# Routing in the first feed forward: VectorE's steps split into one part per pair, list steps at every pair, batches routed at other pairs

**Profile.** One profiled execution on the slowest core, in us unless ns is written; L12 is line 12 of the kernel. 1 busy time (PEld: TensorE's weight loads), 2 busy tenths in 40 slices (PEclk: granted clock), 3 DMA queues, 4 the chain that ended last, 5 costly groups with the idle time before them and its releaser, 6 DMA issues.

```text
span 1739.5 us, 38521 instructions
## 1 busy us (share of the span) xinstructions
PE 1404.7 (81%) x9699; PEld 1136.8 (65%) x9699; DVE 1064.2 (61%) x4392; ACT 1026.0 (59%) x3147; POOL 1113.0 (64%) x1171
## 2 busy tenths in 40 slices
PE   1148889889997999999999999999377777777737
PEld 0137788888985666676666667676166766666735
DVE  4436646654554789888989888888533333333325
ACT  0036666657775777777777777777144555555520
POOL 5777756673760547676767675643757777777750
PEclk9999999999998999999999999999688898989869
DMA  9967767777886312121212121111254444444438
GB/s 375 387 214 243 243 212 235 247 218 212 250 250 207 110 35 65 60 65 57 63 60 65 56 62 53 53 41 41 71 164 134 137 135 133 141 141 132 130 115 361
DMA packets 211057, 259.58 MB, mean 149 GB/s; under 512 B 32288, under 2 KB 171680, under 8 KB 208288
## 3 DMA queue, kind: packets, MB, share of 16 engines
q1 hardware_dynamic: 167696, 166.85, 30.6%
q0 software_dynamic: 43008, 90.25, 15.8%
q10 hardware_dynamic: 144, 0.03, 0.0%
HBM read 126.45 MB, written 130.55 MB: 148 GB/s over the span
## 4 chain that ended last, share of the span: by engine, by line
PE 24%; DVE 17%; issue 9%; DMA 8%; POOL 7%; ACT 2%; SPq 1%; DVEq 0%; POOLq 0%; ACTq 0%
DMA y_rows<-ys,e_index 6%; POOL y_rows L1354 6%; PE bank L796 5%; PE bank L784 4%; PE bank L806 4%; PE bank L817 4%; DVE neg_max L992 4%; DVE prob L1002 3%; PE bank L777 2%; DMA parts<-y_rows 2%; POOL placed_rows L211 2%; PE bank L826 2%; DVE e_match L1402 1%; PE bank L386 1%; DVE rows_of L592 1%
## 5 line engine op out<-in xcount | busy, mean ns | idle before, releaser
L1354 POOL DMA_INDIRECT y_rows<-ys,e_index x320 | 310.1, 969 | 111.6 <-issue 70.7
L211 POOL DMA_INDIRECT placed_rows<-xr,index x256 | 259.7, 1015 | 117.5 <-issue 73.7
L211 POOL DMA_INDIRECT placed_group<-xr,index x256 | 247.4, 966 | 111.7 <-issue 75.0
L901 ACT ACTIVATE prob<-bank,neg_max 128x256 f32<-128x256 f32 x512 | 237.5, 473 | 30.7 <-DVE neg_max L992 29.6
L405 DVE SCALAR_TENSOR_TENSOR z_e_h<-bank,z_xg,z_e_silu 128x96 f32<-128x96 f32 x448 | 121.4, 312 | 197.9 <-ACT z_e_silu L397 182.3
L386 PE MATMUL bank<-expert_s,z_e_xT 128*128 x896 | 192.1, 338 | 12.6 <-ACT z_e_xT L377 5.9
L992 DVE TENSOR_REDUCE neg_max<-bank 128x2 f32<-128x512 f32 x256 | 174.5, 683 | 26.1 <-PE bank L796 26.0
L724 POOL DMA_INDIRECT rows_of<-y_group,index_y x160 | 153.8, 961 | 46.9 <-issue 46.0
L1002 DVE TENSOR_SCALAR prob<-prob,row_inv 128x256 f32<-128x256 f32 x512 | 168.5, 371 | 9.0
L909 ACT ACTIVATE probT<-bank 128x512 f32<-128x512 f32 x256 | 153.7, 600 | 30.1 <-PE bank L806 15.1
L1402 DVE SCALAR_TENSOR_TENSOR e_match<-xg,match 128x8 f32<-128x8 f32 x320 | 54.1, 224 | 187.7 <-DMA y_rows<-ys,e_index 178.6
(11 more groups left out here) (246 smaller groups left out, 3236.7 us busy)
## 6 DMA issues: line engine op xcount, KB each, us to landing
z_xg<-placed_group SPq DMA_DIRECT2D x448, 96.0 KB
xg<-placed_rows SPq DMA_DIRECT2D x320, 104.0 KB
y_group<-z_ys SPq DMA_DIRECT2D x112, 256.0 KB
placed_group<-zeros SPq DMA_DIRECT2D x3, 6144.0 KB
parts<-y_rows SPq DMA_DIRECT2D x16, 1024.0 KB, 20.7
expert_s<-in_expert_w SPq DMA_DIRECT2D x4, 2560.0 KB
placed_rows<-zeros SPq DMA_DIRECT2D x1, 6656.0 KB, 26.5
y_rows<-ys,e_index POOLq DMA_INDIRECT x320
```

What stands on the lines that cost most here:

```text
L211: self.nc.gpsimd.indirect_dma_start(out=table, out_offset=bass.IndirectOffsetOnAxis(ap=self.index[:, r, s, k:k + 1], axis=0), in_=self.xr[ ...
L901: last = nc.scalar.activation(prob[:, h % PROB_SLOTS, qt, :], score_ps(h)[:, qt * SEQ:(qt + 1) * SEQ], ACT.Exp, bias=neg_max[:, h, qt:qt + ...
L1354: nc.gpsimd.indirect_dma_start(out=y_rows, out_offset=bass.IndirectOffsetOnAxis(ap=e_index[:, c // IDX_GROUP % IDX_SLOTS, c % IDX_GROUP:c ...
```

**Old kernel.**

| what | value |
|---|---|
| median of 3 runs | 1739.78 us (1738.52 to 1740.91) |
| the profiled execution's own time | 1741.27 us |
| its span in the profile | 1739.5 us |
| PE busy | 1404.7 us (81%) |
| DVE busy | 1064.2 us (61%) |
| ACT busy | 1026.0 us (59%) |
| POOL busy | 1113.0 us (64%) |
| mean granted clock of TensorE | 0.946 |

**Computes.**

```python
x = L0_attn_x                                              # 16 batches x 256 tokens x 128
x = x + 0.5 * ffn(layernorm(x), gate_w, gate_proj, up_proj, down_proj)     # the change is here
x = x + attention(layernorm(x), Wq, Wk, Wv, Wo, bo)        # 16 heads of 64
x = x + 0.5 * ffn(layernorm(x), gate_w, gate_proj, up_proj, down_proj)

def ffn(x, ...):                      # 64 experts, inner width 96, 8 experts per token
    logits = x @ gate_w.T
    probs = softmax(logits)
    top_w, top_i = top_k(probs, 8)
    top_w = top_w / sum(top_w)
    for each expert e:
        h = silu(x @ gate_proj[e]) * (x @ up_proj[e])
        out += (h @ down_proj[e]) * weight_of_token_for_e   # 0 where e is not among the 8
    return out
```

**Patch.**

`pick` becomes `best_of` and `mask_of`, `slots` becomes `count` and `slots`, and `weigh` can be run in three parts (`weigh_in_parts`). While pairs run, each part has a pair of its own: best at `ROUTED` + 5, mask at + 6, count at + 8, slots at + 9, weights at + 10, + 11 and + 12; it was pick at + 5, slots (with the count) at + 7 and weights at + 8. TensorE's ranks move from + 6 to + 7. The six steps of a list come at six consecutive pairs instead of every second one, and start at pairs 46 and 106 instead of 45 and 115. Batches 11 to 15 start at pairs 53, 62, 73, 84 and 95 instead of 60, 70, 82, 94 and 106; batches 6 to 10 start where they did. The instructions themselves, and all stages outside the pairs of the first feed forward, are the same.

```diff
@@ -123,6 +123,10 @@
                                   ACT.Copy).then_inc(self.logits_taken, 1)
 
     def pick(self, dve, r):
+        self.best_of(dve, r)
+        self.mask_of(dve, r)
+
+    def best_of(self, dve, r):
         nc = self.nc
         dve.wait_ge(self.logits_taken, r + 1)
         for s in range(2):
@@ -130,6 +134,9 @@
         last.then_inc(self.chain, 1)
         dve.wait_ge(self.chain, r * self.CHAIN + 1)
         nc.vector.tensor_scalar(self.neg[:, :], self.best[:, :, 0], -1.0 if self.long_rows else -0.5, None, ALU.mult).then_inc(self.neg_ready, 1)
+
+    def mask_of(self, dve, r):
+        nc = self.nc
         for s in range(2):
             last = nc.vector.match_replace(self.rest[:, s, :], self.best[:, s, :], self.logits_s[:, s, :], PICKED)
         last.then_inc(self.chain, 1)
@@ -157,13 +164,16 @@
         nc.tensor.matmul(total, self.ones[:, :], self.mask[:, 0, :], start=True, stop=False)
         nc.tensor.matmul(total, self.ones[:, :], self.mask[:, 1, :], start=False, stop=True).then_inc(self.ranked, 1)
 
-    def slots(self, dve, r, cnt):
-        nc, ps, at, slot = self.nc, self.ps, r % XR, self.slot_of(r)
+    def count(self, dve, r, cnt):
+        nc, ps, slot = self.nc, self.ps, self.slot_of(r)
         dve.wait_ge(self.ranked, r + 1)
         nc.vector.tensor_tensor(slot, ps[:, 0:2 * E].rearrange("p (s e) -> p s e", e=E),
                                 cnt[:, :].unsqueeze(1).broadcast_to([P, 2, E]), ALU.add).then_inc(self.chain, 1)
         dve.wait_ge(self.chain, r * self.CHAIN + 3)
         nc.vector.tensor_tensor(cnt[:, :], cnt[:, :], ps[:, 2 * E:3 * E], ALU.add).then_inc(self.counted, 1)
+
+    def slots(self, dve, r):
+        nc, at, slot = self.nc, r % XR, self.slot_of(r)
         nc.vector.tensor_tensor(slot, slot, self.mask[:, :, :], ALU.mult).then_inc(self.chain, 1)
         dve.wait_ge(self.chain, r * self.CHAIN + 4)
         keys = self.xr[:, at, :, KEY_COL:KEY_COL + TOP_K] if self.long_rows else self.keys
@@ -176,6 +186,10 @@
             nc.vector.tensor_scalar(self.xr[:, at, :, DEST_COL:DEST_COL + TOP_K], self.dest0[:, :, :], float(r * SEQ * TOP_K), None, ALU.add)
 
     def weigh(self, dve, r):
+        for _part in self.weigh_in_parts(dve, r):
+            pass
+
+    def weigh_in_parts(self, dve, r):
         nc, at = self.nc, r % XR
         dve.wait_ge(self.exp_done, r + 1)
         weight = self.xr[:, at, :, W_COL:W_COL + E]
@@ -187,10 +201,12 @@
             nc.vector.scalar_tensor_tensor(out=weight, in0=half_tanh[:, :, :], scalar=1.0, in1=self.mask[:, :, :], op0=ALU.add, op1=ALU.mult)
             dve.wait_ge(self.ratio, 2 * r + 1)
             nc.vector.reciprocal(below[:, :, :], below[:, :, :]).then_inc(self.ratio, 1)
+            yield
             dve.wait_ge(self.ratio, 2 * r + 2)
             nc.vector.tensor_tensor(weight, weight, below[:, :, :], ALU.mult).then_inc(self.weighed, 1)
         dve.wait_ge(self.weighed, r + 1)
         nc.vector.tensor_reduce(self.sums[:, 0:2], weight, AX.X, ALU.add).then_inc(self.chain, 1)
+        yield
         dve.wait_ge(self.chain, r * self.CHAIN + 6)
         nc.vector.tensor_scalar(self.sums[:, 2:4], self.sums[:, 0:2], 2.0, None, ALU.mult).then_inc(self.chain, 1)
         dve.wait_ge(self.chain, r * self.CHAIN + 7)
...
@@ -1098,8 +1116,8 @@
             def group_of(r):
                 return next(g for g in range(len(GROUPS)) if r < FROM[g + 1])
 
-            ROUTED = dict(zip((0, 9, 18, 27, 36, 60, 70, 82, 94, 106), range(BEFORE, BATCH)))
-            LIST_FROM = (45, 115)
+            ROUTED = dict(zip((0, 9, 18, 27, 36, 53, 62, 73, 84, 95), range(BEFORE, BATCH)))
+            LIST_FROM = (46, 106)
             ALL_PAIRS = range(PAIR_FROM[-1])
             HEAD_START = 8
 
@@ -1209,10 +1227,10 @@
                         router.turn(pe, ROUTED[q - 1])
                     if q - 3 in ROUTED:
                         router.logits(pe, ROUTED[q - 3])
-                    if q - 6 in ROUTED:
-                        router.rank(pe, ROUTED[q - 6])
+                    if q - 7 in ROUTED:
+                        router.rank(pe, ROUTED[q - 7])
                     for n in range(LAST):
-                        if q in range(LIST_FROM[n] + 1, LIST_FROM[n] + 11, 2):
+                        if q in range(LIST_FROM[n] + 1, LIST_FROM[n] + 6):
                             next(later[n])
 
             @block.scalar
...
@@ -1291,14 +1311,19 @@
                     if q in ROUTED:
                         router.norm(dve, ROUTED[q], 2)
                     if q - 5 in ROUTED:
-                        router.pick(dve, ROUTED[q - 5])
-                    if q - 7 in ROUTED:
-                        r = ROUTED[q - 7]
-                        router.slots(dve, r, cnt[group_of(r)])
+                        router.best_of(dve, ROUTED[q - 5])
+                    if q - 6 in ROUTED:
+                        router.mask_of(dve, ROUTED[q - 6])
                     if q - 8 in ROUTED:
-                        router.weigh(dve, ROUTED[q - 8])
+                        router.count(dve, ROUTED[q - 8], cnt[group_of(ROUTED[q - 8])])
+                    if q - 9 in ROUTED:
+                        router.slots(dve, ROUTED[q - 9])
+                    if q - 10 in ROUTED:
+                        weighing = router.weigh_in_parts(dve, ROUTED[q - 10])
+                    if q - 10 in ROUTED or q - 11 in ROUTED or q - 12 in ROUTED:
+                        next(weighing, None)
                     for n in range(LAST):
-                        if q in range(LIST_FROM[n], LIST_FROM[n] + 12, 2):
+                        if q in range(LIST_FROM[n], LIST_FROM[n] + 6):
                             next(later[n], None)
                     if q < 0:
                         continue
```

More of the change, by code:

```diff
@@ L1046, in step @@
                     if r is not None and t == 5:
-                        router.slots(dve, r, cnt[3])
+                        router.count(dve, r, cnt[3])
+                        router.slots(dve, r)
                         router.weigh(dve, r)
@@ L1078, in _ @@
                 router.pick(dve, BATCH - 1)
-                router.slots(dve, BATCH - 1, cnt[3])
+                router.count(dve, BATCH - 1, cnt[3])
+                router.slots(dve, BATCH - 1)
                 router.weigh(dve, BATCH - 1)
@@ L1242, in _ @@
                     router.pick(dve, r)
-                    router.slots(dve, r, cnt[0])
+                    router.count(dve, r, cnt[0])
+                    router.slots(dve, r)
                     router.weigh(dve, r)
@@ L1253, in _ @@
                     router.pick(dve, r)
-                    router.slots(dve, r, cnt[1])
+                    router.count(dve, r, cnt[1])
+                    router.slots(dve, r)
                     router.weigh(dve, r)
```

**Predicted.** TensorE was taken as nearly always busy except where VectorE's routing work holds back h. The gain was 12.4 - 1.5 - 1.0 = 9.9 us, giving a forecast of 1730 us, range 1720 to 1738 us.

**After the run.** Change in run time: -0.51%.

The changed kernel takes 1731.41 us (1727.31 to 1733.47, 4 runs) against 1740.35 us before (1738.52 to 1743.31, 4 runs): 8.9 us less, ratio 0.9949 with a 95% interval of 0.9933 to 0.9965. The profiled execution took 1731.41 us.

The account below looks back on a forecast made before the run.

Parts of the forecast that it names:

- VectorE's lumps hold back h, and TensorE waits: First feed forward's pairs: VectorE's routing work delays the next h; 1.60 us a plain pair, 3.15 us with whole weights.
- Weights give back up to 1.55 us a batch, slots up to 0.71 us, and 55% of the 22.6 us arrives, 12.4 us: Routing pairs: together 2.26 us a batch, ten batches 22.6 us at most; 55% counted because some collisions remain.
- the pair of 2.31 us, put down to the slots: Starts of h: 2.31 us with the slots in between, against 1.60 us in a plain pair.
- only the first part, with the reciprocal, would run over: Weights' 3.15 us pair becomes three pairs, of which only the first, with the 0.95 us reciprocal, was expected to overrun.
- List steps at every pair cost 1.5 us: List steps at every pair make VectorE wait for TensorE within the same pair; 1.5 us taken off the gain.
- The other batches and GpSimd's hole are off the path: Earlier batches 11 to 15 fill GpSimd's 15.36 us hole, but its placements are off the path at the second boundary.
- 1 us taken off since placements bind at the first group boundary: First boundary: placements bind once pairs run ahead, as batches 4 to 9 keep GpSimd's own pace; 1 us off the gain.
- the 2.5 us taken off: Deductions from the 12.4 us gain: 1.5 us for list steps and 1.0 us for placements at the first boundary.
- The attention behind starts earlier and is unchanged: Attention after the feed forward starts earlier by the forecast 9.9 us, with its work unchanged.
- The way to the other side: List steps and the pair 46 collision delay h more than smaller parts free; 1745 us; slower by over 0.2%: 0.06.

**Why the prediction was right, and where its terms were off.**

The main cause of the 8.9 us is the split of the routing weights' work on VectorE, whose instructions stood in one piece between two h (VectorE's product of silu and up, one for each pair of tiles, which TensorE waits for). The kernel before with that split and nothing else takes 14.0 us less (1725.96 against 1739.92 us). The changed kernel with the weights put back in one piece takes 15.1 us more (1746.52 against 1731.41 us); part of that may be where the piece then lies, as at one pair it meets the first step of a list. With all pieces whole and as far behind a batch's start as before, the changed kernel takes 11.0 us more (1742.44 us). The other half of the change, new pairs for the batches and a list step at every pair, gains nothing: that same kernel is it, and takes 1742.44 us against 1740.34 us before.

- *VectorE's lumps hold back h, and TensorE waits: right.* While the pairs run, TensorE's time without a matmul fell from 39.8 to 29.5 us, while its busy time stayed (382.17 and 381.38 us). From 100 to 217 us its weight loads waited 12.4 us for h before and 5.9 us after. The Trainium skill says the same in general: "When the matmul engine is idle waiting for other engines to finish their work, optimize those engines that are blocking the critical path to keep the matmul engine going" (Perfetto Trace Analysis, Optimization Strategies). The trace agrees in that TensorE was idle waiting for h, 12.4 us of weight loads before. VectorE was not made faster (231.23 us busy before, 227.93 us after, for the same 962 records), and moving its work to other gaps was enough.
- *Weights give back up to 1.55 us a batch, slots up to 0.71 us, and 55% of the 22.6 us arrives, 12.4 us: the sum was near, the terms were not, and that it came out was luck.* The weights gave most of theirs: ten times 1.55 us are 15.5 us, and the split of the weights alone brought 14.0 us. In its trace 12.1 us of the gain lie in the pairs that hold the weights and the two behind each (65.9 us before, 53.8 us after). The slots and pick gave nothing that can be measured: with them split as well the kernel gained 11.3 us. A flat 55% on both hid one term that was nearly whole and one near zero, and the two misses cancelled. Two readings behind these terms were off. A long pair is followed by a short one: behind the 3.15 us of the whole weights the next pair took 0.87 us (264.43 to 265.30), so the excess over a plain pair is not all lost. And the pair of 2.31 us, put down to the slots, also holds three steps of the index for the folding, from 260.67 us on to the next h at 261.28 us, which the change does not split. The forecast that only the first part, with the reciprocal, would run over was wrong too: at batch 12 that pair lasted 1.66 us and the one behind it 2.81 us, since the next batch's norm and steps of the folding index fell there. Each added part takes a pair that something else may need, which is a reading of the timeline and was not tried alone.
- *List steps at every pair cost 1.5 us: not contradicted, not shown.* With everything split, a list step at every pair made the kernel 1.5 us slower than one at every second pair (1730.58 against 1729.09 us), within overlapping intervals. One trace of each has 4.1 us between pair 48 and pair 64 (37.5 against 33.4 us).
- *The other batches and GpSimd's hole are off the path: right.* GpSimd's hole shrank from 15.36 to 2.54 us, and nothing came of it: the new order without the split leaves no such hole and takes 1742.44 us against 1740.34 us, ratio 1.0009 (0.9999 to 1.0020). At the second boundary between groups the last placement ends 20 us earlier (354.01 against 373.92 us), and TensorE still waits for the first load of the new group, 2.0 us where it was 2.2 us.
- *1 us taken off since placements bind at the first group boundary: the traces do not bear it out.* GpSimd's pace is unchanged, as forecast: its last placement of the second group ends at 229.65 us before and 229.82 us after. But the first load of that group is issued at 241.16 and 238.50 us, and at 234.18 us with the weights split alone. Each time it comes 1.2 to 1.4 us behind a store that waited for ScalarE's output, so stores held it back, and placements did not. No run isolates the term. List steps and new order together cost 2.3 us in the medians (1731.41 against 1729.09 us with the split alone), close to the 2.5 us taken off, within overlapping intervals.
- *The attention behind starts earlier and is unchanged: right within 1.4 us.* The last h starts 11.2 us earlier (539.43 and 528.23 us), and the span is 9.8 us shorter.
- *The way to the other side, list steps and the collision at pair 46 eating the gain:* the collision is real, and with split weights it costs less than the split frees. The pair where the first part of the weights meets the first list step lasts 3.65 us in the changed kernel, and pairs 48 to 64 take 38.1 us against 34.4 us before. With whole weights on that pair it lasts 5.56 us, and the kernel is 0.39% slower than before (0.27% to 0.51%).

**What to carry to other kernels.**

When an engine that is not the bottleneck runs side work between the bottleneck's hand-overs, look at the length of its longest piece and not only at its sum: here the sum stayed and 14.0 us went. List the gaps between hand-overs, find the piece that overruns one the most, and split that first; splitting the shorter pieces as well gained nothing measurable here, and their parts fell on gaps that other work shares. Read the gap behind a long one too, as part of the loss can be made up there. Filling an idle time of 15 us on a third engine was worth nothing here, since nobody was waiting for it.

**What the runs showed of the hardware.**

RECIPROCAL on VectorE takes 0.95 us for 128x128 f32, where a TENSOR_SCALAR of the same shape takes 0.22 us and a SCALAR_TENSOR_TENSOR 0.28 us at the same place. One instruction was thus 30% of the pair of 3.15 us that held the whole weights before. For 128x2 it takes 0.17 us, as a TENSOR_SCALAR of that shape does. The Trainium skill (VectorE: DVE Perf Modes, First, the fixed hardware budget) says that reciprocal runs as an iterative divide with a repeat count of 8. The trace agrees in that it is far the longest of the group; that the repeats are the reason is not shown.

The granted clock of TensorE fell behind holes, and where it falls differs with the kernel: in the changed kernel around the first list, before it around the boundary of the groups. In the changed kernel it fell at 213.3 us; in the 5 us before that TensorE was busy 3.05 us, in the 10 us before 7.79 us, with no hole over 1.2 us. Before the change it fell at 236.0 us, after 5 us with 3.15 us busy and one hole of 1.85 us. Then TensorE is nearly always busy, at half the clock: 3.24 us from 213.30 to 216.70 us. Windows of the changed kernel, then one of the kernel before:

```profile
210.00:220.00 10.00, 8.25 (x50) 7.54 (x50) 7.31 (x32) 4.46 (x14) 7.57 (x8) 0.83 0.66 210
220.00:230.00 10.00, 8.08 (x50) 7.37 (x50) 5.52 (x21) 5.14 (x16) 7.68 (x8) 0.85 0.70 227
```

```profile
230.00:240.00 10.00, 8.15 (x50) 7.32 (x49) 5.11 (x19) 5.20 (x17) 7.69 (x8) 0.83 0.47 159
```

A mean of 0.83 is 3.4 us of the 10 us at 1.2 GHz and the rest at 2.4 GHz, so some of the busy time in these rows is the same work done slower. These stretches hold 50 matmuls where undisturbed ones hold up to 81, and part of that is holes. The kernel with the weights split alone had 3.4 us at the lower clock over its pairs, against 13.7 us before, and 6.4 us less PE busy time for the same 2796 records (375.82 against 382.17 us). So in that one profiled execution, the fastest of six, fewer holes (28.2 against 39.8 us) and a better clock both show; whether the clock is a steady part of its 14.0 us stays open. It is not what the split lives on: everything split with a list step at every pair had 13.7 us at the lower clock too, and its traced execution took 1733.47 us where that of before took 1741.27 us.
